# Local attention: query rows keep their length, the exponential takes the inverse length as its scale

### What does this kernel compute?

```python
def l2norm(t):
    return t / jnp.clip(jnp.linalg.norm(t, axis=-1, keepdims=True), 1e-12)
...
q = l2norm(q) * qs
k = l2norm(k) * ksc
q, k = rotary_xpos(q, k)
o = local_attention(q, k, v)     # QK_SCALE = 8, masked softmax over 128 keys
```

### What was edited?

The rotated queries are transposed and multiplied with the keys as they are. The maximum over a score row is multiplied by the inverse length of its query in a new small vector operation (`bias`), and the exponential takes the same inverse length as its per-row scale. Keys are still scaled to unit length, now one tile at a time. The floor of the squared length moves from DVE to POOL, `rlength` gets a ring of `T_RING` buffers, and `minus_max` has two buffers in place of four. The transposes of queries wait for the sum of the rotary terms (`added`), not for the scaling. The order tables of all five engines are new; of the 209 lines of the new one only the first are shown.

```diff
@@ -934,13 +934,15 @@
         self.terms = [sb(f"terms{i}", [P, 2, INNER]) for i in range(2)]
 
         self.mask_plain = self.terms[0][:, 0, :].rearrange("p (b n) -> p b n", b=2)
-        self.length2, self.length2_held, self.rlength = (sb(n, [P, 4, LHEADS]) for n in ("length2", "length2_held", "rlength"))
+        self.length2, self.length2_held = (sb(n, [P, 4, LHEADS]) for n in ("length2", "length2_held"))
+        self.rlength = [sb(f"rlength{i}", [P, 4, LHEADS]) for i in range(T_RING)]
         self.qk = [sb(f"qk{i}", [P, 4, INNER]) for i in range(2)]
         self.q_t = [(sb, sb, late)[i](f"q_t{i}", [P, PAIRS, SEQ]) for i in range(T_RING)]
         self.k_t = [(sb, sb, late)[i](f"k_t{i}", [P, PAIRS, SEQ]) for i in range(T_RING)]
         self.v = [(sb, sb, sb, late)[i](f"v{i}", [P, 2, LHEADS, V_ROW]) for i in range(RING)]
         self.v_middle = [sb(f"v_middle{i}", [P, LHEADS, V_ROW]) for i in range(RING)]
-        self.minus_max = [sb(f"minus_max{i}", [P, 2, 2]) for i in range(PAIRS)]
+        self.minus_max = [sb(f"minus_max{i}", [P, 2, 2]) for i in range(2)]
+        self.bias = [sb(f"bias{i}", [P, 2, 2]) for i in range(PAIRS)]
         self.prob_q = [sb(f"prob_q{i}", [P, 2, 2, P]) for i in range(PROB_Q_RING)]
         self.prob = [late(f"prob{i}", [P, 2, SEQ]) for i in range(PROB_RING)]
         self.denom = sb("denom", [P, 2, 2, 1])
@@ -963,14 +965,14 @@
         self.qkv_done, self.turned, self.scored, self.prob_turned, self.pv_done, self.o_turned, self.out_done = sems(
             "qkv_done", "turned", "scored", "prob_turned", "pv_done", "o_turned", "out_done")
 
-        self.terms_done, self.length_done, self.scaled_qk, self.max_found, self.inverted, self.scaled, self.out_written = sems(
-            "terms_done", "length_done", "scaled_qk", "max_found", "inverted", "scaled", "out_written")
+        self.terms_done, self.length_done, self.scaled_k, self.max_found, self.inverted, self.scaled, self.out_written = sems(
+            "terms_done", "length_done", "scaled_k", "max_found", "inverted", "scaled", "out_written")
 
         self.squared, self.v_ready, self.qk_taken, self.exp_done, self.prob_taken, self.o_ready = sems(
             "squared", "v_ready", "qk_taken", "exp_done", "prob_taken", "o_ready")
         self.ones_made, self.v_middle_in = sems("ones_made"), sems(*(f"v_middle_in{i}" for i in range(RING)))
 
-        self.added, self.held, self.rlength_done = sems("added", "held", "rlength_done")
+        self.added, self.held, self.rlength_done, self.bias_made = sems("added", "held", "rlength_done", "bias_made")
 
     N_TABLE_LOADS, N_TABLES = 6, 1
     N_ROTARY = 8
@@ -994,6 +996,10 @@
     def of(self, x, m):
         return x[:, SEQ * (m % BATCH):SEQ * (m % BATCH + 1)]
 
+
+    def of_queries(self, m, pair):
+
+        return self.rlength[m % T_RING][:, 0:4:2, 2 * pair:2 * pair + 2].rearrange("p t e -> p e t")
 
     def load_tables(self, sp):
         sp.wait_ge(*self.region_free)
@@ -1070,7 +1076,10 @@
             which = use % 2
             if m == 0 and use == 0:
                 pe.wait_ge(*self.turn_free)
-            pe.wait_ge(self.scaled_qk, 4 * m + 2 * which + 2)
+            if which:
+                pe.wait_ge(self.scaled_k, 2 * m + 2)
+            else:
+                pe.wait_ge(self.added, 8 * m + 6)
             self.take_misc(pe, (self.qk_taken, 4 * m + use + 1))
             for p in range(2):
                 for tile in range(2):
@@ -1219,20 +1228,16 @@
                 factor = self.rotary[layer][:, which, tile, f:f + 1, :].to_broadcast([P, LHEADS, LHD])
                 nc.vector.tensor_tensor(self.terms[use % 2][:, f, :].rearrange("p (h d) -> p h d", d=LHD), heads, factor,
                                         ALU.mult).then_inc(self.terms_done, 1)
+            at_least(dve, self.held, 4 * (m - 1) + use + 1)
             nc.vector.tensor_reduce(self.length2[:, use, :], self.squares[use % 2][:, :].rearrange("p (h d) -> p h d", d=LHD),
                                     AX.X, ALU.add).then_inc(self.length_done, 1)
-            at_least(dve, self.rlength_done, 4 * (m - 1) + use + 1)
-            dve.wait_ge(self.length_done, 4 * m + use + 1)
-            nc.vector.tensor_scalar(self.length2_held[:, use, :], self.length2[:, use, :], SQ_FLOOR, None,
-                                    ALU.max).then_inc(self.held, 1)
-
-        def to_unit(m, which):
-            dve.wait_ge(self.rlength_done, 4 * m + 3 + which)
-            for tile in range(2):
-                i = 2 * tile + which
-                x = self.qk[m % 2][:, i, :].rearrange("p (h d) -> p h d", d=LHD)
-                r = self.rlength[:, i, :].rearrange("p (h d) -> p h d", d=1).to_broadcast([P, LHEADS, LHD])
-                nc.vector.tensor_tensor(x, x, r, ALU.mult).then_inc(self.scaled_qk, 1)
+
+        def to_unit(m, tile):
+            dve.wait_ge(self.rlength_done, 4 * m + 2 * tile + 2)
+            dve.wait_ge(self.added, 8 * m + 4 * tile + 4)
+            x = self.qk[m % 2][:, 2 * tile + 1, :].rearrange("p (h d) -> p h d", d=LHD)
+            r = self.rlength[m % T_RING][:, 2 * tile + 1, :].rearrange("p (h d) -> p h d", d=1).to_broadcast([P, LHEADS, LHD])
+            nc.vector.tensor_tensor(x, x, r, ALU.mult).then_inc(self.scaled_k, 1)
 
         for m in self.batches(layer):
             for step in range(PREP_STEPS):
@@ -1250,10 +1255,15 @@
 
         for m in self.batches(layer):
             for pair in range(PAIRS):
+                dve.wait_ge(self.scored, PAIRS * m + pair + 1)
+                at_least(dve, self.bias_made, PAIRS * m + pair - 1)
+                minus_max = self.minus_max[pair % 2][:, :, :]
+                nc.vector.tensor_reduce(minus_max, self.scores.rearrange("p e (t k) -> p e t k", t=2),
+                                        AX.X, ALU.max, negate=True).then_inc(self.max_found, 1)
                 at_least(dve, self.exp_done, PAIRS * (m - 1) + pair + 1)
-                dve.wait_ge(self.scored, PAIRS * m + pair + 1)
-                nc.vector.tensor_reduce(self.minus_max[pair][:, :, :], self.scores.rearrange("p e (t k) -> p e t k", t=2),
-                                        AX.X, ALU.max, negate=True).then_inc(self.max_found, 1)
+                dve.wait_ge(self.max_found, PAIRS * m + pair + 1)
+                dve.wait_ge(self.rlength_done, 4 * m + 3)
+                nc.vector.tensor_tensor(self.bias[pair][:, :, :], minus_max, self.of_queries(m, pair), ALU.mult).then_inc(self.bias_made, 1)
                 yield
 
     def vector(self, dve, layer):
@@ -1344,13 +1354,14 @@
 
         for m in self.batches(layer):
             for pair in range(PAIRS):
-                act.wait_ge(self.max_found, PAIRS * m + pair + 1)
+                act.wait_ge(self.bias_made, PAIRS * m + pair + 1)
                 at_least(act, self.prob_turned, PAIRS * m + pair - PROB_Q_RING + 1)
                 for e in range(2):
                     for tile in range(2):
                         exp = nc.scalar.activation(self.prob_q[pair % PROB_Q_RING][:, e, tile, :],
                                                    self.scores[:, e, P * tile:P * tile + P], ACT.Exp,
-                                                   bias=self.minus_max[pair][:, e, tile:tile + 1])
+                                                   bias=self.bias[pair][:, e, tile:tile + 1],
+                                                   scale=self.of_queries(m, pair)[:, e, tile:tile + 1])
                 exp.then_inc(self.exp_done, 1)
                 yield
 
@@ -1401,9 +1412,14 @@
 
         def invert_length(m, use):
 
-            at_least(pool, self.scaled_qk, 4 * m)
+            at_least(pool, self.exp_done, PAIRS * (m - T_RING + 1))
+            at_least(pool, self.scaled_k, 2 * (m - T_RING + 1))
+            pool.wait_ge(self.length_done, 4 * m + use + 1)
+            at_least(pool, self.rlength_done, 4 * (m - 1) + use + 1)
+            nc.gpsimd.tensor_scalar(self.length2_held[:, use, :], self.length2[:, use, :], SQ_FLOOR, None,
+                                    ALU.max).then_inc(self.held, 1)
             pool.wait_ge(self.held, 4 * m + use + 1)
-            nc.gpsimd.tensor_tensor(self.rlength[:, use, :], self.length2_held[:, use, :],
+            nc.gpsimd.tensor_tensor(self.rlength[m % T_RING][:, use, :], self.length2_held[:, use, :],
                                     self.consts["minus_half"][:, 0:LHEADS], ALU.pow).then_inc(self.rlength_done, 1)
 
         for m in self.batches(layer):
@@ -1710,200 +1726,209 @@
 
 ORDERS = {
     "tensor": one_by_one(
-        "project0 3, attention0 1, network 2, prep0 1, network 2, project0 3, network 2, project0 2, network 4, "
...
+        "project0 5, attention0 1, project0 1, network 1, project0 7, network 1, project0 1, network 1, project0 2, "
...
```

### What does the profiler show before the change?

The page is one execution under the profiler, slowest core; times in us unless marked ns, Lnnn a source line. Parts: engine busy times, 40 slices in busy tenths (PEclk is TensorE's granted clock), DMA queues, the critical chain, the costliest instruction groups (busy, mean ns, idle before and its releaser), DMA issues.

```text
span 487.9 us, 10177 instructions; the slowest of 8 cores (484.0 to 487.9 us)
## 1 busy us (share of the span) xinstructions
PE 390.2 (80%) x3624; PEld 264.8 (54%) x3624; DVE 342.1 (70%) x766; ACT 285.1 (58%) x601; POOL 185.3 (38%) x259
## 2 busy tenths in 40 slices
PE   4597877899867997687989789888788998887733
PEld 2233333467744674333436567767666777675522
DVE  5188898563245545678998899899898889756423
ACT  1426665774135324565777587898686878577411
POOL 2886631010011111212474756727481747312010
PEclk9999999899979998759999899999999999989965
DMA  7821130000002012720001251010101010001000
GB/s 210 199 66 43 41 88 6 3 1 1 0 1 69 0 43 53 198 61 19 3 5 24 50 138 34 2 34 2 35 1 34 2 37 1 12 15 44 1 21 12
DMA packets 26708, 19.62 MB, mean 40 GB/s; under 512 B 4225, under 2 KB 23298, under 8 KB 26658
## 3 DMA queue, kind: packets, MB, share of 16 engines
q1 hardware_dynamic: 26658, 18.97, 15.4%
HBM read 8.54 MB, written 0.52 MB: 19 GB/s over the span
## 4 chain that ended last, share of the span: by engine, by line
PE 28%; DVE 28%; ACT 7%; issue 7%; DMA 4%; POOL 3%; SPq 2%; DVEq 0%; POOLq 0%; ACTq 0%
PE psum L70 14%; DVE local_terms L1220 6%; DVE attention_row_max L573 3%; DVE local_length L1222 3%; DMA local_w_qkv<-in_local_w_qkv 2%; ACT local_prob_q L1351 2%; DVE local_minus_max L1255 2%; DVE local_qk L1235 2%; PE psum L1178 2%; PE psum L774 2%; PE psum L452 1%; PE psum L475 1%; SPq L264 1%; DVE gated_whole L1628 1%; ACT gated_gate L1580 1%
## 5 line engine op out<-in xcount | busy, mean ns | idle before, releaser
L573 DVE TENSOR_REDUCE attention_row_max<-psum 128x2 f32<-128x512 f32 x128 | 81.4, 682 | 34.2 <-PE psum L475 33.3
L604 ACT ACTIVATE attention_prob<-psum 128x512 f32<-128x512 f32 x128 | 70.1, 596 | 33.1 <-PE psum L480 32.4
L475 PE MATMUL psum<-attention_k_stack,attention_q_stack 64*128 64x256 bf16 x256 | 47.9, 304 | 22.3 <-DVE attention_row_max L573 15.4
L1406 POOL TENSOR_TENSOR local_rlength<-local_length_held,base_minus_half 128x8 f32<-128x8 f32 x32 | 55.8, 1744 | 0.0
L1399 POOL TENSOR_TENSOR local_qk<-local_terms 128x256 f32<-128x256 f32 x64 | 45.7, 735 | 22.3 <-DVE local_terms L1220 21.9
L70 PE MATMUL psum<-network_hid,network_h_parts 128*128 128x512 f32 x192 | 46.7, 397 | 0.5 <-DVE network_whole L860 0.4
L70 PE MATMUL psum<-local_w_qkv_parts,local_shifted_parts 128*128 128x512 f32 x144 | 45.1, 426 | 2.3 <-DVE local_shifted_parts L75 2.3
L475 PEld LDWEIGHTS psum<-attention_k_stack,attention_q_stack 64*128 64x128 bf16 x256 | 16.0, 99 | 56.4 <-DVE attention_row_max L573 35.1
L1351 ACT ACTIVATE local_prob_q<-psum,local_minus_max 128x128 f32<-128x128 f32 x128 | 36.6, 370 | 14.1 <-DVE local_minus_max L1255 13.7
L480 PE MATMUL psum<-attention_q_stack,attention_k_stack 64*128 64x256 bf16 x256 | 44.0, 291 | 0.8 <-ACT attention_prob L604 0.7
L1220 DVE TENSOR_TENSOR local_terms<-psum,local_rotary 128x512 f32<-128x512 f32 x64 | 40.9, 680 | 2.1 <-ACT local_squares L1306 1.9
(11 more groups left out here) (188 smaller groups left out, 942.8 us busy)
## 6 DMA issues: line engine op xcount, KB each, us to landing
attention_q_stack<-attention_qk_part SPq DMA_DIRECT2D x48, 64.0 KB, 2.0
attention_k_stack<-attention_qk_part SPq DMA_DIRECT2D x48, 64.0 KB, 2.0
local_v_middle<-local_v SPq DMA_DIRECT2D x12, 132.0 KB, 2.4
local_w_qkv<-in_local_w_qkv SPq DMA_DIRECT2D x2, 768.0 KB, 8.5
network_whole<-in_ffn_h SPq DMA_DIRECT2D x1, 1024.0 KB, 8.4
network_hid<-in_ffn_h SPq DMA_DIRECT2D x1, 1024.0 KB, 11.9
gated_w<-in_gated_w SPq DMA_DIRECT2D x2, 384.0 KB, 4.3
local_v_middle<-local_late_v SPq DMA_DIRECT2D x4, 132.0 KB, 2.3
```

The source lines that it names most:

```text
L475: return nc.tensor.matmul(self.scores_q[e][:, qt, :], q[first:first + GROUP_ROWS, u, P * qt:P * qt + P], k[first:first + GROUP_ROWS, u, :] ...
L573: nc.vector.tensor_reduce(self.row_max[(n + 1) % 2][:, :, 2 * u + e], self.scores_q[e], AX.X, ALU.max).then_inc(self.max_found, 1)
L604: nc.scalar.activation(self.prob[u % 4][:, e, :, :], self.scores_k[e], ACT.Exp, scale=float(HD) ** -0.5).then_inc(self.exp_done, 1)
L1406: nc.gpsimd.tensor_tensor(self.rlength[:, use, :], self.length2_held[:, use, :], self.consts["minus_half"][:, 0:LHEADS], ALU.pow).then_inc ...
```

### How fast was the old version?

| what | value |
|---|---|
| time, median of 3 runs | 489.31 us (489.27 to 489.69) |
| profiled execution, its own time | 489.76 us |
| its span on the slowest core | 487.9 us (all cores 484.0 to 487.9 us) |
| PE busy | 390.2 us (80%) |
| PEld busy | 264.8 us (54%) |
| DVE busy | 342.1 us (70%) |
| ACT busy | 285.1 us (58%) |
| POOL busy | 185.3 us (38%) |

### What did the forecast say?

DVE was taken as the fullest engine in the local attention, with PE and ACT also over 80% busy. Winning 5.9 us on DVE and 1 us on queries, paying 3.4 us on ACT, gave 3.5 us less: 485.8 us, range 477 to 493.

### Did it help?

Run time went down by 0.85%.

The changed kernel takes 486.12 us (median of 5 runs, 484.24 to 486.52). Against the kernel before, run beside it (489.69 us), the ratio is 0.9915 with a 95% interval of 0.9885 to 0.9944: 4.1 us faster, give or take 1.4. Runs in which one half of the chip was slower at a lower granted clock are left out of every ratio here, and differences are taken from ratios, not from medians, with 1% counted as 4.89 us; the uncertainty of a difference of two ratios is the root of the sum of their squared half intervals.

The account below looks back on a forecast made before the run.

Parts of the forecast that it names:

- DVE is the fullest engine, and half of what leaves it counts: Local attention: DVE busy 36.1 of 40 us, PE 33.3, ACT 32.9; half of DVE's net loss counts, 5.9 us won.
- DVE would lose 11.7 us net: Local attention: 10.7 us of scalings and 6.6 us of floors leave DVE, 5.6 us of bias products come.
- POOL takes over the floors at DVE's 206 ns, 6.6 us, and has room: Local attention: the 32 length floors move to POOL at DVE's price, some 6.6 us, and POOL has room.
- The second per-row operand of the exponential puts up to 13.8 us on ACT, a quarter is paid, 3.4 us: Local softmax: 108 ns more for each of 128 exponentials; a quarter counts, since ACT still has idle time.
- The queries' shorter way adds 1 us: Local attention: query transposes no longer wait for POOL's power, 1.74 us each; about 1 us won.
- The new order can shift the first half by a us or two either way, and counts as nothing in the sum: First half of the kernel: the new order moves it a us or two either way; no term in the sum.
- The strongest way to a slower kernel: Local attention: ACT bounds, 32 pairs hold scores 0.6 us longer, 5 us unhidden, DVE wins nothing: 494 us; slower by over 0.2%: 0.29.

### Why was the prediction right in its sum, and wrong in what it held of the order?

The forecast was 485.8 us, faster, by less work on DVE; measured were 486.12 us and 0.85% faster. **The main cause is less work on DVE in the local attention, made usable by an order laid for the new durations.** The stretch from the first to the last local exponential went from 179.6 to 176.1 us, and the rest of the kernel stayed (267.5 and 267.2 us ahead of it, 37.6 and 37.4 us behind it). With the DVE time of the query scalings given back as dummy work (11.6 us) the kernel took 5.9 us more; with only the 32 length floors put back on DVE it took 5.8 us more; each undoes the whole gain. With the changed operations in the old order the kernel took 494.25 us, 5.2 us slower than before. The waits of PE between 265 and 455 us (medians of the 8 cores) show both parts: the changed operations cut its waits for DVE from 17.1 us to 12.8 us in the new order and 13.1 us in the old one, while its waits for ACT, 7.9 us before, grew to 9.1 us in the new order and to 16.5 us in the old one. Both parts are needed for this gain. How much the new order would give without the new operations isn't known, as the old operations block in it.

- *DVE is the fullest engine, and half of what leaves it counts.* Right for the size that was tested: 11.6 us given back cost 5.9. For the floors half of the busy time was too low: 5.8 us of time (give or take 1.7) for 7.2 us busy. Each also waits for the reduction right ahead, and with that idle time it is 10.7 us, of which half fits; no run tests that reading by itself.
- *DVE would lose 11.7 us net.* Too much. The bias products were priced at 5.6 us by the reciprocals of the same size; they took 7.8 us. Idle time cancels: 3.1 us left with the floors and 3.0 us came with the products. The groups' net is 16.7 less 7.8, 8.9 us, and DVE's sum over the span fell by 7.5 us on the slowest core and 5.9 us in the median of the cores.
- *POOL takes over the floors at DVE's 206 ns, 6.6 us, and has room.* It took 319 ns each, 10.2 us, and had the room: putting them back on DVE made the kernel slower, not faster.
- *The second per-row operand of the exponential puts up to 13.8 us on ACT, a quarter is paid, 3.4 us.* Right in the new order: 11.8 us came to ACT, 93 to 95 ns each, and with the scale alone left out the kernel was 2.8 us faster (give or take 2.0). It isn't a rule: in the old order the same scale cost 6.7 us (give or take 1.5), over half of it. The Trainium skill states it too ("ScalarE: Activation LUTs", What ACT_TABLE_LOAD costs): each per-partition pointer operand adds about 93 ns to an activation. This trace agrees: 372 ns with the bias alone, 465 ns with bias and scale.
- *The queries' shorter way adds 1 us.* Not seen: with that wait put back the kernel took 485.25 us, 0.3 us from the changed one, within the noise of 1.8 (only the wait for the power was put back, not the scaling of the queries behind it).
- *The new order can shift the first half by a us or two either way, and counts as nothing in the sum.* This is the step that failed. The first half didn't move, and the order's part sits in the local attention: 9.3 us (give or take 1.9) between the two orders with the same operations. The prediction priced the operations as they work in an order that fits them. In the old order those operations cost 5.2 us in place of winning 3.5. What grew there is PE's waiting for ACT (16.5 us against 9.1 us, and 9.0 us in the old order with the scale left out). About a third of that growth, the largest single part, is the score place that a pair holds until its exponentials are done: on the slowest core the score matmuls waited 8.6 us for exponentials in the old order, 5.4 us in the new one, 3.7 us before the change, and 3.5 us in the old order with the scale left out, a kernel that took 487.86 us. That is not all of it. Without the scale the two orders are still 5.5 us apart (give or take 1.6). PE's waits for a DMA of the gated network (2.2 us in the old order without the scale, none in the new one) are a part of it; the rest wasn't found.
- *The strongest way to a slower kernel, ACT as the bound and the score place held longer, 494 us.* That way exists in the old order: 494.25 us, with 6.7 us from the scale and 1.5 us won by the rest. That both are 494 us is partly chance, as the way there was worked out with nothing won on DVE. In the new order ACT did pass DVE (152.8 and 148.6 us of 180), and the kernel still gained.

That the sum came within 0.6 us of the measured gain is partly luck. By the same rule with the terms as they were measured (half of 8.9 us, less 2.8 us, and nothing for the queries) it would be 1.7 us, against 4.1 us measured (give or take 1.4). The relief of DVE and the queries' way were taken 1.4 and 1.0 us too high and the cost of the scale 0.6 us too high, and about 2.4 us of the gain, little more than the noise of these runs, comes from what the sum doesn't hold.

What the parts found don't add up to the net, and this stays open: the time of the scalings 5.9 us and of the floors 5.8 us, less 2.8 us for the scale, would be 8.9 us, and the net is 4.1 us. The bias products, the longer hold of the scores by their place between maximum and exponential, and the two more table loads weren't taken apart; and work put into an order laid without it may cost more than the same work does in an order laid with it. So the 5.9 and 5.8 us are prices in this order, not shares of the gain.

### What carries over to other kernels?

Where several engines are each over 80% busy and hand work to one another in a fixed order, a change of durations and the order that goes with it are one change: don't judge new operations by a run in the old order alone, as a good change can look like a loss there (here 5.2 us slower instead of 4.1 us faster). Moving a factor into an activation's per-row scale isn't free: price it per instruction, and ask what buffer those instructions hold. Small operations that depend on the one just ahead bring idle time as well as busy time (here about 0.1 us for each of 32 floors), and a less full engine can take them at a worse price (here 319 ns on POOL for 206 on DVE) and the kernel still gain.

### What did the runs show of the hardware?

- A DVE product of 128x4 takes 164 ns in the median, yet its mean is 244 ns. The tile's row in the changed kernel has both ends:

```profile
L1266 DVE TENSOR_TENSOR local_bias<-local_minus_max,local_rlength x32: 164/164/664, 270.1 to 445.8; 128x4 f32<-128x4 f32 x32
```

  A few of the 32 took up to four times as long as the median. The timeline shows what they have in common. One of them, with POOL's work beside it:

```profile
277.61 1.82 POOL L1410 TENSOR_TENSOR local_qk<-local_terms 128x256 f32<-128x256 f32 x2
...
278.79 0.66 DVE L1266 TENSOR_TENSOR local_bias<-local_minus_max,local_rlength 128x4 f32<-128x4 f32 x1
```

  All nine on this core that took over 0.2 us ran beside one of POOL's additions of 128x256, and eight of them ended within 0.1 us of the addition's end (here 279.45 and 279.43 us). The ninth (0.21 us) started as the addition ended. Three that ran wholly beside POOL's power of 128x8 took 0.17 us. That the additions hold them is read from this; no run takes the additions away. The nearest row before, a reciprocal of 176 ns that reads PSUM, didn't tell of it.
- Four exponentials in a row cost less than four times one. The timeline of ACT shows 1.14 us for four with the bias alone (370 ns each) and 1.51 us with the scale. Before:

```profile
304.06 1.14 ACT L1351 ACTIVATE local_prob_q<-psum,local_minus_max 128x128 f32<-128x128 f32 x4
```

  Changed:

```profile
304.19 1.51 ACT L1361 ACTIVATE local_prob_q<-psum,local_bias,local_rlength 128x128 f32<-128x128 f32 x4
```

  They overlap, but the added operand is paid in full each time: 0.37 us for four. "ScalarE: Activation LUTs" in the Trainium skill (What ACT_TABLE_LOAD costs) says that back-to-back activations overlap by about 93 ns. These rows show the overlap and somewhat more of it: 113 ns each for the bias alone (4 x 370 less 1140 is 340 ns over three overlaps), 117 ns with the scale (4 x 465 less 1510 is 350 ns).
